# Score rows through DRAM and node sums on VectorE in a two-layer graph attention kernel

### Which function is being tuned?

```python
# N = 4096 nodes, 128 features, adj is 4096 x 4096 of 0 and 1
h = relu(layernorm(x))
hw = h @ W.T
s_i, s_j = hw @ a1, hw @ a2
e = leaky_relu(s_i[:, None] + s_j[None, :], 0.2)
att = softmax(where(adj > 0, e, -9e15), axis=1)
x = x + att @ hw
h = relu(layernorm(x))
x = x + relu((adj * adj) @ h @ W1 + b1)
```

### What was edited?

The score rows of groups 1 and 2 are no longer made by TensorE and ScalarE. VectorE transposes the scores in squares of 32, and SyncE sends them to DRAM and reads them back spread over the partitions; it does so for groups 3 to 7 too, in place of GpSimd. Of the 32 node tiles of the plain sum, TensorE takes 13 ahead of the first chunk (10 before) and 9 behind later chunks; VectorE adds up the other ten in `hsum` (3, 3, 1, 1, 1, 1 in the chunks 2 to 7), and one TensorE product of ones with `hsum` closes the sum. GpSimd clears `s_cols` at the start.

```diff
-SUMS = (2, 10, 13, 16, 19, 22, 25, 28, 32)
+SUMS = (2, 13, 15, 17, 19, 20, 21, 22, 22)
+BESIDE = (0, 0, 3, 3, 1, 1, 1, 1)
@@ SyncE
+            rows = s_dram.rearrange("(j q p) -> q j p", q=P // 32, p=32)
+            for k, (lo, hi) in enumerate(((NB, NT * NB), (NT * NB, NJ))):
+                sp.wait_ge(si_squared, k + 1)
+                for q in range(P // 32):
+                    sp.dma_start(rows[q][lo:hi, :], si_squares[q * 32 + lo:q * 32 + hi, :]).then_inc(row_sent, 16)
+                sp.wait_ge(row_sent, 16 * (P // 32) * (k + 1))
+                sp.dma_start(s_row[:, lo * P:hi * P],
+                             s_dram[lo * P:hi * P].partition_broadcast(P)).then_inc(row_here, 16)
@@ GpSimd
+            p.memset(s_cols[:, :], 0.0).then_inc(consts, 1)
...
-            pool.wait_ge(si_squared, 1)
-            for q in range(P // 32):
-                pool.dma_start(s_dram.rearrange("(j q p) -> q j p", q=P // 32, p=32)[q],
-                               si_squares[q * 32:(q + 1) * 32, :]).then_inc(row_sent, 16)
-            pool.wait_ge(row_sent, 16 * (P // 32))
-            pool.dma_start(s_row[:, NT * IG:], s_dram[NT * IG:].partition_broadcast(P)).then_inc(row_here, 16)
@@ ScalarE
-            act.wait_ge(si_turned, 2)
-            a(s_turned[:, :], aux[0][0:early, 0:P], ACT.Copy).then_inc(s_turned_made, 1)
...
-                if c < NT - 1:
-                    act.wait_ge(row_summed, c + 2)
-                    a(s_row[:, (c + 1) * IG:(c + 2) * IG], aux[1 - c][:, :], ACT.Copy).then_inc(row_made, 1)
...
-            act.wait_ge(row_made, NT)
+            act.wait_ge(row_here, 16)
@@ VectorE
+            def node_sum(c):
+                for k in range(BESIDE[c]):
+                    m = sum(BESIDE[:c]) + k
+                    j = SUMS[-1] + m
+                    if m:
+                        dve.wait_ge(hsum_steps, m)
+                        dv.scalar_tensor_tensor(hsum[:, :], hc[:, j * F:(j + 1) * F], rs[:, j:j + 1], hsum[:, :],
+                                                ALU.mult, ALU.add).then_inc(hsum_steps, 1)
+                    else:
+                        dv.tensor_scalar(hsum[:, :], hc[:, j * F:(j + 1) * F], rs[:, j:j + 1], None,
+                                         ALU.mult).then_inc(hsum_steps, 1)
...
+            dve.wait_ge(si_made, 2)
+            dv.transpose(si_squares[:, :], s_cols[:, 0:NJ]).then_inc(si_squared, 1)
...
                 low_of_f(2 * c + 2)
+                node_sum(c + 1)
                 split_pos(0, c + 1, c + 1)
                 low_of_f(2 * c + 3)
                 split_neg(0, c + 1, c + 1)
-            dve.wait_ge(row_made, NT)
+            dve.wait_ge(row_here, 16)
@@ TensorE
-            nc.tensor.transpose(aux[0][0:NT * NB, 0:P], s_cols[:, 0:NT * NB], ident[:, :]).then_inc(si_turned, 1)
             pe.wait_ge(hc_made, NG)
             pe.wait_ge(x_devs, XQ)
             sum_hn(SUMS[0], SUMS[1])
-            pe.wait_ge(s_turned_made, 2)
-            row(1)
...
             first_chunk()
-            row(2)
             for c in range(1, NCH):
                 chunk(0, c, c)
                 sum_hn(SUMS[c], SUMS[c + 1])
+            pe.wait_ge(hsum_steps, sum(BESIDE))
+            mm(aux[3][:, 0:F], ones[:, :], hsum[:, :], start=False, stop=True,
+               skip_group_check=True).then_inc(lone_summed, 1)
```

More of the change, by code:

```diff
@@ L134, in gat_sum_kernel @@
         s_cols = sb("s_cols", [P, 2 * NJ], F32)
-        s_turned = sb("s_turned", [NT * NB, P], F32)
+        s_turned = sb("s_turned", [NB, P], F32)
+        hsum = sb("hsum", [P, F], F32)
         si_squares = sb("si_squares", [P, NJ], F32)
@@ L197, in gat_sum_kernel @@
         xab_high, xab_made = sems("xab_high xab_made")
-        lone_summed, lone_made = sems("lone_summed lone_made")
+        hsum_steps, lone_summed, lone_made = sems("hsum_steps lone_summed lone_made")
         e_steps, e_made = sems("e_steps e_made")
@@ L465, in _ @@
                     act.wait_ge(e_made, 2)
-                    act.wait_ge(row_here, 16)
+                    act.wait_ge(row_here, 32)
                 group(g)
@@ L543, in _ @@
             dve.wait_ge(x_devs, 1)
+            dve.wait_ge(consts, 5)
             scores_of(0).then_inc(si_made, 1)
@@ L730, in group @@
                         if not isinstance(g, int):
-                            dve.wait_ge(row_here, 16)
+                            dve.wait_ge(row_here, 32)
                         keys(g + 1, 0, t + NCH)
@@ L744, in group @@
                         dve.wait_ge(si_late, 1)
+                        dve.wait_ge(row_sent, 16 * (P // 32))
                         dv.transpose(si_squares[:, :], s_cols[:, 0:NJ]).then_inc(si_squared, 1)
@@ L791, in sum_hn @@
                 for j in range(lo, hi):
[L792 to L795, removed]
+                    mm(aux[3][:, 0:F], rs[:, j:j + 1].to_broadcast([P, P]), hc[:, j * F:(j + 1) * F],
+                       start=(j == 0), stop=False, skip_group_check=True)
             pe.wait_ge(a_spread, 2)
@@ L817, in cols, with first_row @@
                 last.then_inc(cols_summed, 1)
-            def row(g):
+            def first_row():
                 for b in range(NB):
-                    j, k = g * NB + b, NB if g == 0 else NT * NB
-                    last = mm(aux[g % 2][:, b * P:(b + 1) * P], ident[0:k, j:j + 1].to_broadcast([k, P]),
-                              s_turned[0:k, :], start=True, stop=True, skip_group_check=True)
+                    last = mm(aux[0][:, b * P:(b + 1) * P], ident[0:NB, b:b + 1].to_broadcast([NB, P]),
+                              s_turned[:, :], start=True, stop=True, skip_group_check=True)
                 last.then_inc(row_summed, 1)
@@ L837, in _ @@
             pe.wait_ge(s_turned_made, 1)
-            row(0)
+            first_row()
             pe.wait_ge(ht_by_dve, 2)
@@ L846, in _ @@
                skip_group_check=True).then_inc(smax_spread, 1)
-            pe.wait_ge(si_made, 2)
-            pe.wait_ge(row_made, 1)
-            nc.tensor.transpose(aux[0][0:NT * NB, 0:P], s_cols[:, 0:NT * NB], ident[:, :]).then_inc(si_turned, 1)
             pe.wait_ge(hc_made, NG)
```

### What does the profiler show before the change?

The page is one execution under the profiler, slowest core; times in us unless marked ns, Lnnn a source line. Parts: engine busy times, 40 slices in busy tenths (PEclk is TensorE's granted clock), DMA queues, the critical chain, the costliest instruction groups (busy, mean ns, idle before and its releaser), DMA issues.

```text
span 394.6 us, 8575 instructions
## 1 busy us (share of the span) xinstructions
PE 384.1 (97%) x3334; PEld 305.5 (77%) x3334; DVE 226.3 (57%) x733; ACT 201.1 (51%) x437; POOL 74.8 (19%) x141
## 2 busy tenths in 40 slices
PE   3999999999999999999999999999999999999996
PEld 2989999988988988988988988987544554554596
DVE  5987988897777777777777777774210310110112
ACT  4999995667677667667667667642100000000000
POOL 3952210047050060021131130020342000000000
PEclk9999999999999999999999999999999999999999
DMA  7799999504999969403868865000099992000000
GB/s 239 59 108 107 108 107 108 52 2 134 107 107 107 106 61 107 45 0 31 76 60 77 76 57 50 0 0 2 3 103 108 125 126 45 27 23 6 27 28 28
DMA packets 15127, 27.05 MB, mean 69 GB/s; under 512 B 1920, under 2 KB 2816, under 8 KB 14976
## 3 DMA queue, kind: packets, MB, share of 16 engines
q0 software_dynamic: 11792, 22.30, 56.1%
q1 hardware_dynamic: 3024, 4.39, 3.3%
q10 hardware_dynamic: 288, 0.07, 0.1%
HBM read 87.56 MB, written 2.11 MB: 227 GB/s over the span
## 4 chain that ended last, share of the span: by engine, by line
PE 95%; DVE 3%; DMA 1%; issue 0%; SPq 0%; ACT 0%
PE acc L874 28%; PE aux L957 28%; PE aux L877 19%; PE acc L882 5%; PE acc L880 5%; PE aux L792 2%; PE acc L940 2%; PE aux L915 2%; DMA x<-x_dram 1%; DVE M L514 1%; PE aux L909 1%; PE acc L893 1%; PE aux L822 1%; DVE st L498 1%; PE acc L809 1%; PE acc L902 0%
## 5 line engine op out<-in xcount | busy, mean ns | idle before, releaser
L874 PE MATMUL acc<-XAB,pos 128*128 128x258 f16 x1008 | 225.0, 273 | 0.0
L877 PE MATMUL aux<-XAB,neg 128*128 128x258 f16 x672 | 151.0, 272 | 0.0
L376 ACT ACTIVATE key<-s_row,bsj 128x512 fp8e4<-128x512 f32 x192 | 123.7, 710 | 33.4 <-DVE neg L611 33.2
L874 PEld LDWEIGHTS acc<-XAB,pos 128*128 128x128 fp8e4 x1008 | 98.4, 98 | 9.2
L957 PE MATMUL aux<-M,h 128*128 128x512 fp8e4 x384 | 84.2, 379 | 0.0
L882 PE MATMUL acc<-XAB,neg 128*128 128x129 f16 x336 | 74.9, 223 | 0.0
L880 PE MATMUL acc<-XAB,neg 128*128 128x129 f16 x336 | 73.7, 219 | 0.0
L877 PEld LDWEIGHTS aux<-XAB,neg 128*128 128x128 fp8e4 x672 | 65.4, 97 | 8.0
L957 PEld LDWEIGHTS aux<-M,h 128*128 128x128 f16 x384 | 37.5, 98 | 43.5
L604 DVE TENSOR_TENSOR pos<-M,key 128x512 uint32<-128x512 uint32 x64 | 44.3, 692 | 44.6 <-PE acc L882 32.9
L773 DVE TENSOR_TENSOR tt<-acc,b 128x128 f32<-128x128 f32 x32 | 7.2, 283 | 90.6 <-PE acc L940 90.6
(11 more groups left out here) (103 smaller groups left out, 319.5 us busy)
## 6 DMA issues: line engine op xcount, KB each, us to landing
M<-adj_dram POOLq DMA_DIRECT2D x64, 256.0 KB, 13.0
XAB<-adj_dram POOLq DMA_DIRECT2D x16, 256.0 KB, 19.9
x<-x_dram SPq DMA_DIRECT2D x8, 256.0 KB, 4.7
out_dram<-x SPq DMA_DIRECT2D x7, 256.0 KB, 2.0
s_row<-s_dram POOLq DMA_DIRECT2D x1, 1280.0 KB, 7.0
out_dram<-x SPq DMA_DIRECT2D x1, 128.0 KB, 1.8
out_dram<-x SPq DMA_DIRECT2D x2, 64.0 KB, 1.5
w<-w_dram ACTq DMA_DIRECT2D x1, 64.0 KB, 4.1
```

Source lines behind the costliest of these rows:

```text
L376: last = a(key[:, o + k * IG:o + (k + 1) * IG].bitcast(F8), s_row[:, g * IG:(g + 1) * IG], ACT.Relu, bias=bsj[:, j:j + 1], scale=BIG, satu ...
L874: mm(acc[b][:, 0:2 * W], dp, XA[:, j, :, :].rearrange("p k w -> p (k w)"), start=first, stop=end, skip_group_check=True)
L877: last = mm(aux[b][:, 0:2 * W], dn, XB[:, j, :, :].rearrange("p k w -> p (k w)"), start=first, stop=end, skip_group_check=True)
```

### What were the times without the change?

| what | value |
|---|---|
| median of 3 runs | 396.55 us |
| the profiled execution's own time | 396.51 us |
| its span | 394.6 us |
| TensorE (PE) busy | 384.1 us, 97% |
| VectorE (DVE) busy | 226.3 us, 57% |
| ScalarE (ACT) busy | 201.1 us, 51% |
| PE's share of the chain that ended last | 95% |
| granted PE clock | 0.9 or more of full speed in every slice |

### What was expected?

TensorE, busy 97%, was taken as the limit until VectorE's last `neg`: 56.9 + 3.6 + 0.25 = 60.75 us for group 0's end against 63.55, a gain of 2.8 us; predicted 393.7 us, range 391.2 to 396.5.

### What happened to the run time?

Faster: a run takes 0.93% less time than it did.

The changed kernel takes 392.65 us (median of 9 runs, 392.37 to 393.43); the kernel before took 396.75 us in the same comparison (9 runs, 394.63 to 398.29). The ratio is 0.9907, with a 95% interval of 0.9879 to 0.9934: faster by 0.9%. The traced executions have spans of 390.8 and 394.6 us, 3.8 us apart.

What follows compares the result with a forecast made beforehand.

Steps and rivals of the forecast that it cites:

- The last `neg` sets the end of group 0: End of group 0: TensorE's saving is only partly usable; it follows VectorE's last `neg`, gaining 2.8 us, the rest becoming short waits.
- The last `neg` comes near 56.9 us, as before: VectorE, chunk 7 of group 0: new sums fill its idle time, so `neg` stays near 56.9 us (56.85 before).
- What the forecast added behind the last `neg`: TensorE, end of group 0: 3.6 us and 0.25 us after 56.9 give 60.75 us, against 63.55 before.
- The sums on VectorE fill idle time: VectorE, chunks 2 to 7: sums of 0.35 us each fill idle time ahead of `pos`, 1.03 us in chunk 2, 0.39 in chunk 4.
- TensorE sheds about 5.1 us: TensorE, group 0: 2.4 us saved against 1.35 added ahead of the first chunk, 1.1 from row 2, 3.0 behind chunks.
- the three tiles more ahead of it: TensorE ahead of the first chunk: three more node tiles at 0.45 us each cost 1.35 us.
- the saving behind the chunks: TensorE behind the chunks of group 0: 22 tiles become 9 and one product, saving 3.0 us.
- The rows might arrive late: DMA: small sends and spread row queue behind adjacency loads, group 1's keys start 4 us late; time then about 398 us.

### Why was the prediction right, and where its steps missed?

The forecast was 393.7 us, a gain of 2.8; measured were 392.65 us, about 4 us less than the 396.7 of the kernel before.

**The main cause.** The change takes work off TensorE at the start of the program and between the chunks of group 0, and makes room for it on VectorE by taking the row copies off ScalarE, whose keys of chunk 3 then end at 36.31 instead of 37.71 us. Group 1 starts at 59.60 instead of 63.51 us, and the 331 us behind it are the same. Neither half does it alone. With the rows through DRAM alone the kernel took 394.0 us (group 1 from 60.89 us): TensorE, at 4.35 us a chunk, was the limit. With the node sums shared out anew alone it took 393.9 us (60.93 us): ScalarE, still copying rows, gave its keys every 4.17 us from a later start, and TensorE stood some 0.3 us for the last `neg` (its own work would have let chunk 7 start at 56.75 us; it started at 57.02). Together they take all three engines close to level: 3.96 us a chunk on VectorE, 3.63 + 0.27 on TensorE, 4.18 on ScalarE, whose keys lead `pos` by 1.13 us in chunk 3 and by 0.29 in chunk 7.

How much each half brings depends on the execution of the kernel before that one starts from. From the one just named, with group 1 at 63.51 us, each half brings 2.6 us and both 3.9. From its quicker execution, with group 1 at 61.69 us, they bring 0.8 us each and 2.1 together (0.8 is low for the sums, whose traced execution was 0.6 us later than that one from its first `neg` on). There the rows leave the start of chunk 1 where it was (30.25 and 30.23 us); what they bring is that `neg` no longer holds up chunks 2 and 3, since ScalarE's keys come sooner.

**The last `neg` sets the end of group 0 (right, and the main point).** The forecast said that TensorE sheds more than can be used and then follows VectorE. With nine more tiles taken off TensorE, 2.2 us of work, group 1 started only 0.11 us earlier, as much as that execution was early from its first `neg` on, and the waits for `neg` grew from 2.2 to 3.8 us. It is a near thing: in the changed kernel TensorE's own work would have let chunk 7 start at 55.66 us, and `neg` ended at 55.63.

**The last `neg` comes near 56.9 us, as before (missed by 1.3 us).** This is the term that was mis-sized. The forecast had each sum at 0.35 us just filling VectorE's idle 0.39 us, so that a chunk keeps its 4.18 us. In chunks 2 and 3 that was near (three sums moved `pos` by 0.97 and 1.04 us against idle times of 1.03 and 1.22); in the later chunks it was not. On VectorE's timeline a single sum moves the next operation by 0.26 us (41.14 to 41.40), and ScalarE, relieved of 1.4 us of copies, no longer holds `pos` back: four chunks at 3.96 us and a gain of 0.4 us at chunk 3 put the last `neg` at 55.63 us. What the forecast added behind the last `neg`, one chunk and one closing product on TensorE, came as it said: chunk 7 from 55.69 us, 3.63 us of chunk and 0.28 of closing product give 59.60.

**The sums on VectorE fill idle time (right).** With nine of the ten left out, group 1 started 0.3 us earlier (59.29), and VectorE was idle 0.4 us a chunk again, waiting for ScalarE's keys.

**TensorE sheds about 5.1 us (too little, and of no effect).** Its busy time fell by 6.1 us. Most of the extra is the first chunk, whose 16 products took 1.95 instead of 3.26 us; no instruction of it was changed. It turned into the 1.34 us wait ahead of chunk 1. Besides, the three tiles more ahead of it cost 0.7 us and not 1.35 (eleven took 4.27 us, eight 3.55), and the saving behind the chunks was 2.7 us and not 3.0.

**The time of before (a step that was not taken).** The forecast took one trace, of a span of 394.6 us, for the kernel. The same kernel also runs in 392.8 us, with group 1 from 61.69 us, when TensorE steps up its pace sooner. Against that execution the change brings 2.1 us (61.69 - 59.60), less than the 2.8 forecast; the other 1.8 us is time that the kernel before loses in some executions and the changed one lost in none of its nine, whose spans lie within 0.9 us (390.6 to 391.5). Its wait of 1.34 us ahead of chunk 1 could take up part of a late step. But that isn't shown: in no trace of the changed kernel or of a variant of it did the step come as late as in the slower executions of before. And with the node sums shared out anew alone, where TensorE's own work still sets the start of chunk 1, ten spans lay within 1.2 us (391.6 to 392.8). So whether the changed kernel absorbs the late step or just doesn't meet it stays open. Either way the ratio depends on which executions of before are compared: the changed kernel with nine tiles less on TensorE or on VectorE, about as quick as the changed one, measured 0.994 beside a median of 395.0, the change itself 0.9907 beside 396.75.

**The rows might arrive late (did not happen).** The forecast's way to no gain was that the new row stands in line behind the adjacency loads. The four sends ahead of it did take 6.3 us, but the 512 KB landed near 36 us, 8.7 us after the issue; ScalarE used them first, from 53.15 us.

### What carries over to other kernels?

When an engine at 97% is relieved, work out the period of the next engine in the chain, stage by stage; the gain ends there, and work moved onto that engine costs only what its idle time ahead of the critical operation doesn't hold. Look for a second move that lifts the third engine too: here TensorE stayed the limit with the one half, and ScalarE became it with the other. And trace the kernel before more than once when its times scatter: part of a gain can be time that the kernel before loses only in some of its executions.

### What did the runs show of the hardware?

TensorE's pace at the start doubles at a time that varies between executions of one program. Products of 258 columns came one per 0.11 us in the quick first chunk ((1.95 - 0.27) / 15), which is 2.3 columns a ns, near the 2.4 GHz level. In the two traces of the kernel before with spans near 394.7 us most of that chunk ran at one per 0.21 us, 1.2 columns a ns, the 1.2 GHz level, with a median record of 422 ns against 273. In the third, the step came among the node sums, near 23 instead of 29 us, after the same instructions. The granted clock does not show it. From 24 to 29.7 us, of the kernel before in the spans of 394.6 and 392.8 us (columns: length, busy time and count of TensorE, granted clock, DMA share, GB/s):

```profile
24.00:29.70 5.70, 5.70 (x28) 1.00 1.06 108
```

```profile
24.00:29.70 5.70, 5.70 (x64) 1.00 1.07 109
```

Both rows say 1.00 and fully busy, with 28 and 64 products in the same time (the 64 reach further into the program and hold 32 of half the width and eight more of the short ones). The pace must be read from the records themselves. The Trainium skill, "TensorE: Matmul & The Clock Gate", section "Seeing it yourself", warns that recorded clock events can be unreliable on this chip; these rows agree. The Trainium skill, same page, section "What's actually happening", says that one kernel shows different numbers of slow products from run to run and that no fixed count should be fitted; the traces agree, and here the difference was worth 1.8 of 394.6 us, since TensorE's front lay on the critical path.
